# The last two attention projections in a kernel of two graph and mixture layers: tile by tile with their norms, routing and sending of tokens

## The edit

The phases `proj1`, `ln3` and `ln4` become one, and so do `proj2`, `ln5` and `route`. In each, products, additions, statistics, normalised rows and transposes of a tile follow each other, one tile behind the other. The two norms of `ln3` and `ln4` are taken from one set of statistics. `proj1` writes the residual to `out`, and `proj2` adds its rows to it by an accumulating transfer that POOL starts. Logits follow two tiles behind; choice of experts and slots are made in two halves of five tiles, and so is the sending of rows: 10 indirect transfers at the end of the second merged phase, and 10 at the start of `experts`. The first three blocks of expert weights are loaded in the second merged phase. In `experts` the loads of the slot table move from the queue of SP to that of POOL, and the load of the gates to a later point of an expert.

```diff
+HALVES = [(0, 5), (5, NT)]
...
-def routing_phase(p, xn, xbuf, dest, entry):
...
-def experts_phase(p, xbuf, dest, entry, table, out):
+def experts_phase(p, xn, raw, xbuf, dest, entry, table, out):
...
         @block.gpsimd
         def _(pool):
             for c in range(2):
+                for t in range(*HALVES[1]):
+                    pool.indirect_dma_start(
+                        xbuf[:, :], bass.IndirectOffsetOnAxis(ap=dest[:, c, t:t + 1], axis=0),
+                        xn[:, t, :], None).then_inc(scattered, 16)
+            for c in range(2):
                 for t in range(NT):
                     pool.indirect_dma_start(
                         table[:, :], bass.IndirectOffsetOnAxis(ap=dest[:, c, t:t + 1], axis=0),
                         entry[:, c, t, :], None).then_inc(entered, 16)
+            pool.wait_ge(entered, 16 * 2 * NT)
+            pool.dma_start(slots[:], table[0:TRASH, :].rearrange("(a p) n -> p a n", p=CT)).then_inc(slots_in, 16)
+            pool.wait_ge(slots_in, 16)
+            pool.tensor_scalar(token[:], slots[:, :, 0], float(N), None, ALU.add).then_inc(token_ready, 1)
             pool.wait_ge(token_ready, 1)
 
...
+            for k in range(RS):
+                sp.sem_inc(raw_in[k], 16)
+            sp.wait_ge(scattered, 16 * 2 * (HALVES[1][1] - HALVES[1][0]))
             load_x(0)
-            for c in range(RS):
-                load_raw(c, c)
-            sp.wait_ge(entered, 16 * 2 * NT)
-            sp.dma_start(slots[:], table[0:TRASH, :].rearrange("(a p) n -> p a n", p=CT)).then_inc(slots_in, 16)
 
             def body(e, last):
                 for c in range(HC):
-                    if c == 2:
+                    if c == 5:
 
                         sp.wait_ge(y_ready, e * 6 + 1)
+                        sp.wait_ge(entered, 16 * 2 * NT)
                         sp.dma_start(gates[:].bitcast(I32), table[bass.ds(e * CAP, CAP), :].rearrange("(a p) n -> p a n", p=CT)
                                      ).then_inc(gates_in, 16)
...
-            dve.wait_ge(slots_in, 16)
-            dve.tensor_scalar(token[:], slots[:, :, 0], float(N), None, ALU.add).then_inc(token_ready, 1)
...
+class Projection:
+    def __init__(self, f, p, yT, w_name, banks):
+        self.p, self.yT, self.w_name = p, yT, w_name
+        self.raw = f.sb("w_raw", [128, KC, D])
+        self.w = [f.sb(s, [128, KC, D], F32R) for s in ("w_hi", "w_lo")]
+        self.yt = [f.sb(s, [128, 3, KC, TP + 1], F32R) for s in ("y_hi", "y_lo")]
+        self.w_in = [f.sem(f"w_in{k}") for k in range(KC)]
+        self.w_hi_ready, self.w_lo_ready, self.y_hi_ready, self.y_lo_ready = (
+            f.sem(s) for s in ("w_hi_ready", "w_lo_ready", "y_hi_ready", "y_lo_ready"))
+        self.ring = f.ring("product", banks, ["dve"] * (2 * NT))
+    def load(self, sp):
+        for k in range(KC):
+            sp.dma_start(self.raw[:, k, :], self.p.d[self.w_name][:, k * D:(k + 1) * D]).then_inc(self.w_in[k], 16)
+    def y_high(self, act, t):
+        if t >= 3:
+            act.wait_ge(self.ring.filled, 2 * (t - 3) + 2)
+        act.copy(self.yt[0][:, t % 3, :, 0:TP], self.yT[:, :, tile_cols(t)]).then_inc(self.y_hi_ready, 1)
+    def begin_high(self, act):
+        self.y_high(act, 0)
+        for k in range(KC):
+            act.wait_ge(self.w_in[k], 16)
+            act.copy(self.w[0][:, k, :], self.raw[:, k, :]).then_inc(self.w_hi_ready, 1)
+        for t in range(1, 3):
+            self.y_high(act, t)
+    def y_low(self, dve, t):
+        dve.wait_ge(self.y_hi_ready, t + 1)
+        dve.tensor_tensor(self.yt[1][:, t % 3, :, 0:TP], self.yT[:, :, tile_cols(t)],
+                          self.yt[0][:, t % 3, :, 0:TP].bitcast(F32), ALU.subtract).then_inc(self.y_lo_ready, 1)
+    def begin_low(self, dve):
+        self.ring.open(dve, "dve")
+        self.y_low(dve, 0)
+        for k in range(KC):
+            dve.wait_ge(self.w_hi_ready, k + 1)
+            dve.tensor_tensor(self.w[1][:, k, :], self.raw[:, k, :], self.w[0][:, k, :].bitcast(F32),
+                              ALU.subtract).then_inc(self.w_lo_ready, 1)
+        for t in range(1, 3):
+            self.y_low(dve, t)
+    def product(self, pe, t):
+        pe.wait_ge(self.y_lo_ready, t + 1)
+        for half in range(2):
+            u = 2 * t + half
+            self.ring.acquire(pe, 0, u)
+            for k in range(KC):
+                if u == 0:
+                    pe.wait_ge(self.w_lo_ready, k + 1)
+                mm = split_product(pe, self.ring.bank(u)[0:TP, 0:HALF], [[y[:, t % 3, k, 0:TP] for y in self.yt]],
+                                   [[x[:, k, half * HALF:(half + 1) * HALF] for x in self.w]],
+                                   first=(k == 0), last=(k == KC - 1))
+            mm.then_inc(self.ring.filled, 1)
+    def add(self, dve, t, to):
+        for half in range(2):
+            u = 2 * t + half
+            self.ring.await_filled(dve, 0, u)
+            r = to[:, half * HALF:(half + 1) * HALF]
+            self.ring.give(dve.tensor_tensor(r, self.ring.bank(u)[0:TP, 0:HALF], r, ALU.add), u)
+        self.ring.await_emptied(dve, 0, 2 * t + 1)
+class TileStats:
+    def __init__(self, f):
+        self.stats = f.sb("stats", [TP, 2, 2, 6])
+        self.mv = f.sb("mean_var", [TP, NT, 2])
+        self.plus, self.inverse, self.scale = (f.sb(s, [TP, NT, 2]) for s in ("plus", "inverse", "scale"))
+        self.inverse_ready, self.scale_ready = f.sem("inverse_ready"), f.sem("scale_ready")
+    def moments(self, dve, step, t, x):
+        for h in range(2):
+            step.add(dve.bn_stats(self.stats[:, t % 2, h, :], x[:, h * HALF:(h + 1) * HALF]))
+        step.wait()
+        step(dve.bn_aggr(self.mv[:, t, :], self.stats[:, t % 2, :, :].rearrange("p a b -> p (a b)")))
+        step.add(dve.tensor_scalar(self.plus[:, t, 0:1], self.mv[:, t, 1:2], LN_EPS, None, ALU.add))
+        step(dve.tensor_scalar(self.plus[:, t, 1:2], self.mv[:, t, 1:2], 1.0 + LN_EPS, LN_EPS * LN_EPS, ALU.mult, ALU.add))
+        step(dve.reciprocal(self.inverse[:, t, :], self.plus[:, t, :]))
+        dve.tensor_tensor(self.inverse[:, t, 1:2], self.inverse[:, t, 1:2], self.plus[:, t, 0:1],
+                          ALU.mult).then_inc(self.inverse_ready, 1)
+    def root(self, act, t):
+        act.wait_ge(self.inverse_ready, t + 1)
+        act.activation(self.scale[:, t, :], self.inverse[:, t, :], ACT.Sqrt).then_inc(self.scale_ready, 1)
+def projection_norms_phase(p, yT, x_from, x_to, z_to):
...
+        @block.sync
+        def _(sp):
+            def fetch(t):
+                sp.dma_start(x[:, t % 3, :], x_from[t * TP:(t + 1) * TP, :]).then_inc(x_in[t % 3], 16)
+            proj.load(sp)
+            for t in range(3):
+                fetch(t)
+            sp.dma_start(w[:], p.d["ln1_w"].partition_broadcast(TP)).then_inc(w_in, 16)
+            for t in range(NT):
+                proj.ring.await_emptied(sp, 0, 2 * t + 1)
+                sp.dma_start(x_to[t * TP:(t + 1) * TP, :], x[:, t % 3, :]).then_inc(x_out[t % 3], 16)
+                sp.wait_ge(z_ready, t + 1)
+                sp.dma_start(z_to[t * TP:(t + 1) * TP, :], z[:, t % 3, :]).then_inc(z_out[t % 3], 16)
+                if t + 3 < NT:
+                    sp.wait_ge(x_out[t % 3], 16 * (t // 3 + 1))
+                    fetch(t + 3)
+            for t in range(NT - 3, NT):
+                sp.wait_ge(x_out[t % 3], 16 * (t // 3 + 1))
+                sp.wait_ge(z_out[t % 3], 16 * (t // 3 + 1))
+        @block.tensor
+        def _(pe):
+            def turn(t):
+                pe.wait_ge(normed, t + 1)
+                for half in range(2):
+                    turned.acquire(pe, 0, 2 * t + half)
+                    for k in range(3):
+                        c = (3 * half + k) * 128
+                        mm = pe.transpose(turned.bank(2 * t + half)[:, tile_cols(k)], xn[:, t % 3, c:c + 128],
+                                          p.ident[0:TP, 0:TP])
+                    mm.then_inc(turned.filled, 1)
+            for t in range(NT):
+                proj.product(pe, t)
+                if t:
+                    turn(t - 1)
+            turn(NT - 1)
+        @block.scalar
+        def _(act):
+            def high(t):
+                for half in range(2):
+                    turned.await_filled(act, 0, 2 * t + half)
+                    act.copy(part(0, t, half), full(t, half)).then_inc(hi_ready, 1)
+            proj.begin_high(act)
+            for t in range(NT):
+                if t + 3 < NT:
+                    proj.y_high(act, t + 3)
+                if t:
+                    high(t - 1)
+                norm.root(act, t)
+            high(NT - 1)
+        @block.vector
+        def _(dve):
+            step = Chain(dve, dve_step)
+            turned.open(dve, "dve")
+            def low(t):
+                for half in range(2):
+                    dve.wait_ge(hi_ready, 2 * t + half + 1)
```

(193 more changed lines are left out.)

222 lines of the change are left out of this document (106 added, 116 removed).

## The program it belongs to

```python
x = x + _L1_gnn_ref(xn, edge_index, ...) + _L1_mix_ref(...)        # ends in: out @ Wo
z = _layernorm(x)                                                  # input of the last block
# last block, input z
z = z + (causal_attention(layer_norm(z, ln1_w)) @ c_proj_w.T)
x_ln = layer_norm(z, ln2_w)
logits = x_ln @ w_g.T
top_vals, top_idx = top_k(logits, 2)            # gates: softmax over the two
slot = exclusive cumsum over (token, choice) of the one-hot of the chosen expert
valid = slot < cap
dispatched = einsum('tec,td->ecd', sec, x_ln)   # token rows to their expert's slots
h = gelu(einsum('ecd,edh->ech', dispatched, c_fc))
out = einsum('ech,ehd->ecd', h, c_proj_e)
x = x + z + einsum('tec,ecd->td', cb, out)
```

## Baseline

| what | value |
|---|---|
| time, median of 3 runs | 4520.77 us (4515.18 to 4522.96) |
| the profiled execution: its time, its span | 4515.5 us, 4513.6 us |
| PE busy | 3742.5 us (83%) |
| DVE, ACT, POOL busy | 2185.1 us (48%), 1576.5 us (35%), 337.1 us (7%) |
| PE's share of the chain that ended last | 23% (experts) |
| granted clock in slices 23, 29, 30 of 40 (112.8 us each) | 0.7, 0.8, 0.5 |
| busy tenths of PE in the same slices | 4, 6, 4 |
| `ln4`: first two casts of 4 transposes of a tile group each | start 2598.75 and 2599.58 us, 0.83 us apart |
| `ln5`: 6 transposes (12 records) of PE | 2.73 us |
| `proj2`: one addition of half a tile by DVE | 0.56 us |
| `ln5`: statistics of 10 tiles on DVE; subtract and scale of one tile; its product with the weights | 9.30 us; 0.67 us; 0.96 us |
| `ln5`: first of these statistics starts | 3261.21 us |
| `route`: from the copy of the logits to the last entry of the slots on DVE, two waits for PE inside | 3322.20 to 3341.73 us |
| `route`: slot sums on PE for 10 tiles | 3328.36 to 3336.93 us |
| `experts`: transposes of expert 0's tokens start after their load; DVE splits them | 3396.28 us; 3411.78 to 3417.43 us |

### One profiled run, no edit

One profiled execution on the slowest core, in us unless ns is written; L12 is line 12 of the kernel. 1 busy time (PEld: TensorE's weight loads), 2 busy tenths in 40 slices (PEclk: granted clock), 3 DMA queues, 4 the chain that ended last, 5 costly groups with the idle time before them and its releaser, 6 DMA issues. The chain is left out here.

```text
span 4513.6 us, 62186 instructions
## 1 busy us (share of the span) xinstructions
PE 3742.5 (83%) x22671; PEld 3269.1 (72%) x22671; DVE 2185.1 (48%) x4333; ACT 1576.5 (35%) x3123; POOL 337.1 (7%) x233
## 2 busy tenths in 40 slices
PE   5687898799992877899898479998647999999998
PEld 2376788799992556866676456666537999999998
DVE  7798223566664534244433444444424444444443
ACT  8342222466651302033433033444103333333332
POOL 1043001000000200100000000000122000000000
PEclk9998898899996977999996789999858999999999
DMA  3033211222211010200001210000325443444442
GB/s 121 6 136 130 82 43 61 88 83 76 78 43 61 34 64 24 92 22 10 10 0 38 101 55 11 12 11 1 127 69 172 143 147 141 163 145 150 155 152 86
DMA packets 120676, 354.69 MB, mean 79 GB/s; under 512 B 42545, under 2 KB 67875, under 8 KB 104830
## 3 DMA queue, kind: packets, MB, share of 16 engines
q1 hardware_dynamic: 111861, 339.61, 21.4%
q0 software_dynamic: 8576, 11.72, 1.4%
HBM read 284.51 MB, written 70.45 MB: 79 GB/s over the span
## 5 line engine op out<-in xcount | busy, mean ns | idle before, releaser
L148 PE MATMUL psC<-experts_xT_hi,experts_fc_hi 128*128 128x312 f32 x1152 | 360.7, 313 | 44.4 <-issue 29.9
L148 PE MATMUL psC<-experts_xT_lo,experts_fc_hi 128*128 128x312 f32 x1152 | 359.0, 312 | 0.0
L148 PE MATMUL psC<-experts_xT_hi,experts_fc_lo 128*128 128x312 f32 x1152 | 358.4, 311 | 0.0
L2979 DVE TENSOR_TENSOR experts_pr_lo<-experts_raw,experts_pr_hi 128x1536 fp32r<-128x1536 f32 x96 | 168.8, 1758 | 265.1 <-ACT experts_pr_hi L2932 265.1
L148 PEld LDWEIGHTS psC<-experts_xT_hi,experts_fc_hi 128*128 128x128 f32 x1152 | 222.7, 193 | 47.5 <-issue 31.4
L2932 ACT CAST experts_pr_hi<-experts_raw 128x1536 fp32r<-128x1536 f32 x96 | 141.8, 1477 | 295.6 <-PE psB L148 295.6
L148 PEld LDWEIGHTS psC<-experts_xT_hi,experts_fc_lo 128*128 128x128 f32 x1152 | 222.9, 193 | 0.0
L148 PEld LDWEIGHTS psC<-experts_xT_lo,experts_fc_hi 128*128 128x128 f32 x1152 | 222.3, 193 | 0.0
L2979 DVE TENSOR_TENSOR experts_fc_lo<-experts_raw,experts_fc_hi 128x1536 fp32r<-128x1536 f32 x96 | 168.7, 1758 | 106.3 <-ACT experts_fc_hi L2929 102.5
L2938 ACT ACTIVATE experts_h<-psC 128x312 f32<-128x312 f32 x192 | 82.6, 431 | 392.5 <-PE psC L148 392.5
L148 PE MATMUL psA<-gat_e_hi,gat_h_hi 125*128 125x250 f32 x600 | 168.7, 281 | 20.5 <-DVE gat_e_lo L1596 20.5
(11 more groups left out here) (533 smaller groups left out, 10746.2 us busy)
## 6 DMA issues: line engine op xcount, KB each, us to landing
experts_raw<-in_experts SPq DMA_DIRECT2D x96, 1536.0 KB
gat_at<-AT_saved SPq DMA_DIRECT2D x20, 610.4 KB
x_saved<-x SPq DMA_DIRECT2D x30, 375.0 KB
x<-x_saved SPq DMA_DIRECT2D x30, 375.0 KB
h_hi_saved<-heads_h_hi SPq DMA_DIRECT2D x20, 500.0 KB
h_lo_saved<-heads_h_lo SPq DMA_DIRECT2D x20, 500.0 KB
gat_h_hi<-h_hi_saved SPq DMA_DIRECT2D x16, 625.0 KB
gat_h_lo<-h_lo_saved SPq DMA_DIRECT2D x16, 625.0 KB
```

The lines of the kernel that those rows point to most:

```text
L148: mm = pe.matmul(out, a[k][x], b[k][y], start=(first and k == 0 and m == 0), stop=(last and k == n - 1 and m == 2))
L2979: dve.tensor_tensor(out, full, high.bitcast(F32), ALU.subtract).then_inc(ready, 1)
```

## On the chip

The edit saved 2.9% of the run time.

| | before | after |
|---|---|---|
| time, median | 4519.69 us (4515.18 to 4522.96, 4 runs) | 4391.94 us (4376.67 to 4400.81, 4 runs) |
| ratio, 95% interval | | 0.9713 (0.9691 to 0.9735) |
| profiled execution: time, span | 4515.5 us, 4513.6 us | 4376.67 us, 4374.9 us |
| PE, DVE, ACT, POOL busy | 3742.5, 2185.1, 1576.5, 337.1 us | 3724.0, 2170.1, 1584.6, 329.5 us |

What follows compares the result with a forecast made beforehand. The prediction took chains of phases waiting on each other as the bound, and PE once merged. Savings of 61 and 79 us, together 140, less 4 for collisions of weight loads and accumulating transfers with tile loads, gave 4385 us, range 4362 to 4415.

Steps and rivals of the forecast that it cites:

- the 140 us of the sum: Both rewritten stretches: 61 us saved in the first and 79 us in the second, together 140 us, before 4 given back.
- First stretch: From tile 0's products done to the causal weights cast: 146.8 us should become 86 us, 61 us saved.
- bound by PE: Merged phases: PE sets the pace, DVE work behind it; first stretch 7.6 us a tile, nine further tiles 69 us.
- The change of phase: End of the first stretch: change of phase with the load of the causal weights, about 8 us, as now.
- The last tile's own work: First stretch: the last tile's addition, statistics, roots, rows, transposes and splits add about 9 us.
- Second stretch: From tile 0's last addition to the first expert product: 239 us should become 160 us, 79 us saved.
- the norm and gate weights queued behind the first loads: Start of the second stretch: PE waits for these weights, about 5 us more before tile 0.
- Nine tiles: Second stretch: nine tiles at 9.3 us (products, transposes, logits) are 84 us; the first slots add 3 us.
- the first half of the sends: Second stretch, after the last product: POOL issues ten sends, landing in 28 us; last tile's choice and slots take about as long.
- the second half landed: Second stretch, before the token load and split: ten more sends take 28 us.
- no longer delay the splits: End of the second stretch: the expert weights are there by then and no longer delay the splits; no separate size given.
- The way to the other side: Second stretch: slow accumulating transfers hold tiles for buffers, 35 us each; stretch 390 us, whole 4610 us; slower given 0.03.

## Review

### Why the prediction came near, and where its steps missed

The main cause of the measured gain of 127.8 us (4519.69 to 4391.94 us, ratio 0.9713, 0.9691 to 0.9735) is what was forecast: the small phases between projection and next matmul phase, each of which waited for all ten tiles of the one before, now run behind the products of the tiles. In the traces the two rewritten stretches give 52.0 and 66.3 us, and the kernel with the first merge alone (the first projection and its two norms) took 4471.05 us (ratio 0.9897). (In that kernel's trace the first stretch fell by 48.4 us; another 18.7 us came from the loop restarts below.) The forecast of 4385 us, however, was near by luck, because two misses offset each other: the stretches gave 22 us less than the 140 us of the sum, and 24.4 us came from where none was forecast.

- **First stretch, 61 us forecast, 52.3 measured from tile 0's products to the causal weights** (94.5 us are left where 86 were summed). The step that failed is "bound by PE", with tiles every 7.6 us, 69 us for nine. PE's part was right, even generous: tiles come every 7.0 us while they have their rows. From the seventh tile on they come 8.4 to 9.5 us apart, DVE waits 12.2 us in all for rows, and the nine take 71.6 us. Each tile now needs three transfers of 375 KB in its own time (x in, x out, z out). Transfers of 125 rows go at 0.32 of the 16 engines and 128 to 130 GB/s, before and after alike, so three take about 9 us. With each cut into 112 and 13 rows the pace was 7.0 us to the end, the stretch fell from 110.5 to 91.0 us and the kernel to 4368.2 us (ratio 0.9662, 0.9631 to 0.9693). Moving only SP's waits left the stretch at 109.4 us, with nearly all tiles 8.3 to 9.0 us apart. The Trainium skill (DMA: Bandwidth & Descriptors, Why a DMA increments its semaphore by 16 and not by 1) states that a transfer is spread over the largest number of engines up to 16 that divides the slowest dimension of both its sides. An estimate by that rule gives 5 engines for 125 rows, a share of 5/16 or 0.31, and 16 engines for 112 rows. The traces agree, with 0.32 for 125 rows and, after the cut, 0.50 on average with pauses between. No trace counts the engines, and no other cut was tried, so that it is the number of rows and not the cutting as such is argued: weights of 128 rows went at a share of 0.94 and 321 GB/s in the same queue (3116 to 3123 in the changed kernel).
- **The change of phase, 8 us forecast "as now".** This is the term that was furthest off in the first stretch. 15.7 us passed from ACT's last split to the cast of the causal weights. SP, which loads these weights, had first waited 12.8 us for the last stores of the tiles, which the slow transfers had put off; with the transfers cut at 112 rows the 15.7 us became 6.2. The last tile's own work took 7.1 us where 9 were given.
- **Second stretch, 79 us forecast, 66.3 measured.** Mis-sized was the start: 5 us more were given to the norm and gate weights queued behind the first loads; it was 14.7 us (tile 0's last addition 30.0 us behind the first cast instead of 15.3), with PE waiting 22.7 us for the gate weights. This is the same rate again: ahead of them stand three tiles and the norm weights, four transfers of 125 rows and 375 KB, and at the 131 GB/s of this trace they take 11.7 us by estimate. Nine tiles took 81.4 us where 84 and 3 for the first slots were given: seven of them came 6.4 to 9.0 us apart, under the 9.3 given, and the last two 13.7 and 12.0, where DVE chose the experts of the first half and made their slots between two tiles. From the last addition to the first expert product 76.6 us where 68 were given: the first half of the sends held the phase for 31.6 us (28), the second half landed after 28.5 us (28), token load and split took 16.5 us (12). Moving PE's wait for the gate weights to a later product (and SP's waits in the other phase) took 2.8 us off the time to the last addition, which is within the spread, since DVE then waited for the same weights, and PE for POOL's mask.
- **The expert weights loaded ahead, "no longer delay the splits".** Worth nothing that shows: with their load put back to the start of the expert phase the kernel took 4387.43 us (ratio 0.9714, the same), as the weights have the 40 us of the second sends to arrive in.
- **The expert stretch, for which nothing was forecast, gave 24.4 us.** It is no merit of the merges. At each of the six restarts of PE's expert loop the traces show its instructions fetched anew, in pieces of 16 KB about 3 us apart. In the kernel before, the first product came only after the second piece had been fetched: 4.4 to 5.9 us a time, 29.9 us in all, against 1.6 to 2.2 and 11.1 us after. The other 5.6 us are PE's slower products behind the long gaps: in the 7 us behind each restart the granted clock was 0.59 to 0.76 before, and 1.00 in four of six after, and PE's busy time in the stretch fell by 6.2 us for the same products. The changed kernel with 36 and 39 idle instructions of PE ahead of the loop took 4408.7 and 4407.2 us (the latter in one run), with an expert stretch of 1092.4 and 1091.6 us; with 42 and 47 it was back at 1070.7 and 1072.2 us, 4388.0 and 4394.4 us. That the kernel before has its loop at such a place is read from its fetches, which are like those with 39 instructions; the 47 instructions should have reproduced its place by their count and did not. Putting the order of SP's queue back changed nothing (1071.9 us). The Trainium skill (Runtime: NRT & Kernel Launch, Instruction fetch mechanics) states that instructions are prefetched in order only, in blocks of 16 KiB, and that a taken branch to a block that is not held has to fetch it before the engine goes on. The fetches in these traces agree: pieces of 16 KB, one of them 2.6 to 2.9 us ahead of each first product of a pass in the changed kernel.
- **The way to the other side,** accumulating transfers so slow that tiles wait for buffers, did not come: in the second merged phase one tile waited 3.6 us for its rows.

What stays open: the causal phase, untouched, took 541.0 us before and 543.9 to 546.0 us in the later traces. PE was busy 489.4 us in it before and 494.4 us after for the same 3,084 products, at a granted clock of 0.97 and 0.96; why the clock was granted otherwise is not known. The four executions of the changed kernel lie between 4376.67 and 4400.81 us, and only the fastest has a trace. The time ahead of the change also differs from run to run, between 2458 and 2472 us to the first projection, so that differences of under 10 us between the variants rest on the stretches of the traces and not on the times. The second merge was not run by itself.

### What to carry to other kernels

Where several small phases stand between two long ones and no engine is full in them, streaming the tiles through can pay: here 52 of 162 us and 66 of 254 us went. Once tiles stream, count the bytes that each tile moves in its own time and at which rate transfers of that shape go: 125 rows got 130 GB/s here, and a cut at 112 rows took 19.5 us off the first stretch. The same rate holds for what is queued at the start and the end of such a phase, where the two terms furthest off lay. After a change to a program with long loops, look at the restarts of the loops as well. Here three instructions ahead of the loop made 21 us, and such a gain or loss says nothing of the idea of the change.

### What the runs showed of the hardware

- Transfers of 125 rows of 3 KB stayed at 0.32 of the 16 DMA engines and 128 to 130 GB/s, stores alone and stores mixed with loads; cut into 112 and 13 rows the average was 0.50 in a stretch with pauses. Weight loads of 128 rows reached 0.94 and 321 GB/s.
- PE's instructions arrive in pieces of 16 KB. At a loop restart the second was fetched about 3 us behind the first. The six restarts idled PE 11 to 14 us in all or 27 to 30 us, and 18 us in the kernel with the first merge alone. Three instructions more or less ahead of the loop (39, in one run, or 42) made the difference, 1091.6 or 1070.7 us for the same work.
- Behind restarts in which PE had idled 4.4 to 5.9 us the granted clock was 0.59 to 0.76 over the next 7 us; behind idle times of 1.6 to 2.2 us it was 1.00 in four of six. At a granted clock of 0.50 (1.2 GHz) PE's products of 312 columns started 0.26 us apart, at 1.00 (2.4 GHz) 0.145 us.
